# Attention with queries and keys made transposed, split by GpSimd and placed by on-chip transfers

## What was changed

The projections make queries and keys transposed: channels on partitions, first halves of all heads in one tile, second halves in another, 512 tokens wide, in fp32. Bias and rotation factors are applied by VectorE in one instruction each, GpSimd adds the pairs, and the result goes to DRAM channel by channel. Attention loads a group's 64 query and 64 key rows into one tile; GpSimd splits it into three bf16 parts of 128 x 1024; 12 transfers within SBUF place the parts into the slots of three rotating buffers. There is one maximum for 1024 keys, negated as it is made. The output of the value products is stored unnormalised and transposed with its denominators, and one batch at a time is read back, multiplied by the reciprocals and stored again. The output projection uses the transposed context as it comes. The loops are unrolled.

```diff
+def qkv_rope(nc, xnT_d, wqk_d, bqk_d, wv_d, bv_d, cos_d, sin_d, qk_d, v_d):
+    N = 512
+    HALVES = T // N
+    BLOCKS = B * HALVES
+    UNITS = 2 * BLOCKS
+    NX, NO, NV = 4, 4, 3
...
+                for u in range(UNITS):
+                    i, w = u // 2, u % 2
+                    b, t0 = i // HALVES, i % HALVES * N
+                    act.wait_ge(turned_ready, FLOOR + u + 1)
+                    for two in range(2):
+                        act.dma_start(qk_d[b, w, :, two * 8:two * 8 + 8, t0:t0 + N], turned[u % NO][:, two, :]
+                                      ).then_inc(stored[u % NO], 16)
+                    if w == 1:
+                        act.wait_ge(v_ready, FLOOR + i + 1)
+                        act.dma_start(v_d[i * N:(i + 1) * N, :].rearrange("(t p) d -> p t d", p=P), v[i % NV][:]
+                                      ).then_inc(v_stored[i % NV], 16)
...
+                        for two in range(2):
+                            for k in range(KD):
+                                ins = pe.matmul(mm[w][:, two, :], wqk[:, k, 2 * w + two, :], xT[i % NX][:, k, :],
+                                                start=k == 0, stop=k == KD - 1)
+                        ins.then_inc(made, 1)
...
+                for u in range(UNITS):
+                    i, j = u // 2, u % 2
+                    dve.wait_ge(made, FLOOR + u + 1)
+                    if u >= 2:
+                        dve.wait_ge(turned_ready, FLOOR + u - 1)
+                    for two in range(2):
+                        bias = bqk[:, 2 * j + two:2 * j + two + 1]
+                        dve.scalar_tensor_tensor(by_cos[j][:, two, :], mm[j][:, two, :], bias, table(cos, u), ALU.add, ALU.mult)
+                        ins = dve.scalar_tensor_tensor(by_sin[j][:, two, :], mm[j][:, two, :], bias, table(sin, u),
+                                                       ALU.add, ALU.mult)
+                    ins.then_inc(multiplied, 1)
...
+                    pool.tensor_tensor(turned[u % NO][:, 0, :], by_cos[j][:, 0, :], by_sin[j][:, 1, :], ALU.subtract)
+                    pool.tensor_tensor(turned[u % NO][:, 1, :], by_sin[j][:, 0, :], by_cos[j][:, 1, :], ALU.add
+                                       ).then_inc(turned_ready, 1)
...
+    NB = 3
+    LEAD, TURN_AT = 6, 2
+    NO = 4
+    Q_SLOT = (0, 0, 0, 1, 1, 2)
+    K_SLOT = (0, 1, 2, 0, 1, 0)
...
+    def items_of(period):
+        later, own = [], []
+        if period + 2 < NG:
+            later = [("s", period + 2, u) for u in range(LEAD)]
+        if period + 1 < NG:
+            first = LEAD if period >= 0 else 0
+            own = [("s", period + 1, u) for u in range(first, WIDE)]
+            return own + later[:TURN_AT] + [("t", period + 1, 0)] + later[TURN_AT:]
+        return []
...
+        s = [st.ps(f"s{j}", [P, 2, 512]) for j in range(2)]
...
+                def slots_in(n):
+                    if n >= NB:
+                        sp.wait_ge(st_done, FLOOR + SINGLES * (n - NB + 1))
+                    sp.wait_ge(low_ready, FLOOR + n + 1)
+                    for slot in range(S6):
+                        for w, (dst, part) in enumerate(((QT, Q_SLOT), (KT, K_SLOT))):
+                            src = parts[part[slot]][n % 2][w * GW:(w + 1) * GW, :]
+                            sp.dma_start(dst[n % NB][slot * HD:(slot + 1) * HD, :, :],
+                                         src).then_inc(qk_in[n % NB], 16)
...
+                def context_out(half):
+                    g, c = half // 2, half % 2
+                    cols = slice(c * 512, c * 512 + 512)
+                    sp.wait_ge(o_evac, FLOOR + half + 1)
+                    for h in range(HG):
+                        r = (g % G * HG + h) * HD
+                        sp.dma_start(ctxT_d[g // G, r:r + HD, cols], osb[half % NO][32 * h:32 * h + HD, :]
+                                     ).then_inc(stored[half % NO], 16)
+                        sp.dma_start(den_d[g // G, g % G * HG + h:g % G * HG + h + 1, cols],
+                                     osb[half % NO][32 * h + HD:32 * h + HD + 1, :]).then_inc(stored[half % NO], 16)
+                def sums_in(b):
+                    for half in range(8 * b + 4, 8 * b + 8):
+                        sp.wait_ge(stored[half % NO], FLOOR + 16 * 2 * HG * (half // NO + 1))
+                    sp.dma_start(den[:], spread(den_d, b)).then_inc(den_in, 16)
+                def inverse_out(b):
+                    sp.wait_ge(inverted, FLOOR + b + 1)
+                    sp.dma_start(spread(rden_d, b), den[:]).then_inc(r_stored, 16)
+                def rows_in(b):
+                    sp.wait_ge(r_stored, FLOOR + 16 * (b + 1))
+                    if b >= 1:
+                        sp.wait_ge(ctx_stored, FLOOR + 16 * b)
+                    for k in range(KD):
+                        sp.dma_start(rb[:, k, :], rden_d[b, k * 8:(k + 1) * 8, :].rearrange(
+                            "h (a t) -> h a t", a=1).broadcast_to([8, HD, T])).then_inc(r_in, 16)
+                    sp.dma_start(num[:], ctxT_d[b].rearrange("(k p) t -> p k t", p=P)).then_inc(num_in, 16)
+                def context_back(b):
+                    sp.wait_ge(divided, FLOOR + b + 1)
+                    sp.dma_start(ctxT_d[b].rearrange("(k p) t -> p k t", p=P), num[:]).then_inc(ctx_stored, 16)
...
+                def place_max(n):
+                    pool.wait_ge(aug_dve, FLOOR + 2 * n + 1)
+                    for h in (2, 3):
+                        pool.tensor_copy(QT[n % NB][96:P, h, :], QT[n % NB][96:P, 0, :]).then_inc(aug_pool, 1)
+                def split(n):
+                    j = n % 2
+                    pool.wait_ge(q_in[j], FLOOR + 32 * (n // 2 + 1))
+                    if n >= 2:
+                        pool.wait_ge(qk_in[(n - 2) % NB], FLOOR + 16 * 2 * S6 * ((n - 2) // NB + 1))
+                    pool.tensor_copy(hi[j][:], qin[j][:]).then_inc(hi_ready, 1)
+                    pool.wait_ge(hi_ready, FLOOR + n + 1)
+                    pool.tensor_tensor(rest[:], qin[j][:], hi[j][:], ALU.subtract).then_inc(rest_ready, 1)
+                    pool.wait_ge(rest_ready, FLOOR + n + 1)
+                    pool.tensor_copy(mid[j][:], rest[:]).then_inc(mid_ready, 1)
+                    pool.wait_ge(mid_ready, FLOOR + n + 1)
+                    pool.tensor_tensor(low[j][:], rest[:], mid[j][:], ALU.subtract).then_inc(low_ready, 1)
+                def divide(b):
+                    pool.wait_ge(r_in, FLOOR + 32 * (b + 1))
+                    pool.wait_ge(num_in, FLOOR + 16 * (b + 1))
+                    pool.tensor_tensor(num[:], num[:], rb[:], ALU.mult).then_inc(divided, 1)
...
+                def score(item, halves=(0, 1)):
+                    kind, n, u = item
+                    i = nth[item]
+                    if i >= 2 and 0 in halves:
+                        pe.wait_ge(freed, FLOOR + i - 1)
+                    if kind == "t":
+                        pe.wait_ge(naug_ready, FLOOR + n + 1)
+                        trb = s[i % 2][:, 0, :].bitcast(BF16)
+                        for t in range(NT):
+                            ins = pe.transpose(trb[96:P, t * P:(t + 1) * P], naug[:, t, :], identb[:])
+                    else:
+                        h, t = u // NT, u % NT
+                        if u == 0 and 0 in halves:
+                            pe.wait_ge(qk_in[n % NB], FLOOR + 16 * 2 * S6 * (n // NB + 1))
+                        for c in halves:
+                            ins = pe.matmul(s[i % 2][:, c, :], QT[n % NB][0:ROWS, h, t * P:(t + 1) * P],
+                                            KT[n % NB][0:ROWS, h, c * 512:(c + 1) * 512], start=True, stop=True)
+                    if 1 in halves:
+                        ins.then_inc(scored, 1)
...
+                for g in range(NG):
+                    todo = items_of(g)
+                    for k in range(SINGLES):
+                        score_T(g, k)
+                        if todo:
+                            score(todo[0], (k % 2,))
+                            if k % 2 == 1:
+                                todo.pop(0)
+                                if todo and todo[0][0] == "t":
+                                    score(todo.pop(0))
+                        if k % HG == HG - 1:
+                            if before is not None and before[2] == k // HG % 2:
+                                times_v(*before)
+                                before = (before[0], before[1], 1) if before[2] == 0 else None
+                            if k % (2 * HG) == 2 * HG - 1:
+                                before = (g, k // (2 * HG), 0)
...
+                def evacuate(half):
+                    act.wait_ge(pv_done, FLOOR + STEPS * (half + 1))
+                    if half >= NO:
+                        act.wait_ge(stored[half % NO], FLOOR + 16 * 2 * HG * (half // NO))
+                    act.activation(osb[half % NO][:], o[:], ACT.Copy).then_inc(o_evac, 1)
...
+                def take_max(item):
```

(236 more changed lines are left out.)

453 lines of the change are left out of this document (147 added, 306 removed).

## The program it belongs to

```python
def _L0_attn_ref(x, Wq, bq, Wk, bk, Wv, bv, Wo, bo):
    def proj(W, b):
        return (x @ W + b).reshape(B, T, NUM_HEADS, HEAD_DIM).transpose(0, 2, 1, 3)
    q = _rope(proj(Wq, bq))
    k = _rope(proj(Wk, bk))
    v = proj(Wv, bv)
    scores = jnp.einsum('bhqd,bhkd->bhqk', q, k) / jnp.sqrt(jnp.asarray(HEAD_DIM, dtype=x.dtype))
    attn = jax.nn.softmax(scores, axis=-1)
    ctx = jnp.einsum('bhqk,bhkd->bhqd', attn, v)
    ctx = ctx.transpose(0, 2, 1, 3).reshape(B, T, D_MODEL)
    return ctx @ Wo + bo

x = L0_attn_x
x = x + _L0_attn_ref(_layernorm(x, axis=-1), L0_attn_Wq, ...)
...
```

## The kernel as it stood

| | us |
|---|---|
| median of three runs (5752.02 to 5757.44) | 5754.93 |
| profiled execution, its own time | 5762.14 |
| profiled execution, span | 5760.3 |
| TensorE busy | 4983.9 (87%) |
| VectorE busy | 3617.0 (63%) |
| ScalarE busy | 2337.1 (41%) |
| GpSimd busy | 1395.1 (24%) |
| stretch with the output projection, 2122 to 2216 us | 94.0, DMA share 0.86 |

### One profiled run, no edit

One profiled execution on the slowest core, in us unless ns is written; L12 is line 12 of the kernel. 1 busy time (PEld: TensorE's weight loads), 2 busy tenths in 40 slices (PEclk: granted clock), 3 DMA queues, 4 the chain that ended last, 5 costly groups with the idle time before them and its releaser, 6 DMA issues. The chain is left out here.

```text
span 5760.3 us, 89991 instructions
## 1 busy us (share of the span) xinstructions
PE 4983.9 (87%) x30524; PEld 3338.5 (58%) x30716; DVE 3617.0 (63%) x5388; ACT 2337.1 (41%) x3637; POOL 1395.1 (24%) x1247
## 2 busy tenths in 40 slices
PE   5889999999999985399998478776599999989999
PEld 3433333333333334388887234333599999988888
DVE  7878888888788864511111487786566777654443
ACT  1057777777777752022222333332222222223333
POOL 3822222222222211044443001010132333320000
PEclk9979999999999997599999588787699999999999
DMA  5500000000000029133332601112944554445453
GB/s 201 181 14 22 15 22 15 22 21 16 22 15 22 16 74 312 57 85 71 60 72 38 232 29 58 35 53 67 314 97 97 111 97 97 97 99 211 177 181 132
DMA packets 487590, 512.21 MB, mean 89 GB/s; under 512 B 58336, under 2 KB 445408, under 8 KB 478944
## 3 DMA queue, kind: packets, MB, share of 16 engines
q1 hardware_dynamic: 277856, 316.99, 17.3%
q10 hardware_dynamic: 184960, 159.40, 11.1%
q0 software_dynamic: 24576, 33.57, 3.6%
HBM read 291.65 MB, written 218.23 MB: 89 GB/s over the span
## 5 line engine op out<-in xcount | busy, mean ns | idle before, releaser
L662 DVE TENSOR_REDUCE att_mx<-att_s 128x1 f32<-128x512 f32 x2112 | 1307.6, 683 | 150.8 <-PE att_s L542 146.9
L643 ACT ACTIVATE att_pt<-att_sT 128x512 f32<-128x512 f32 x2048 | 1079.1, 599 | 437.0 <-PE att_sT L571 271.3
L542 PE MATMUL att_s<-att_KT,att_QT 96*128 96x512 bf16 x2112 | 823.9, 393 | 36.9 <-DVE att_mx L662 15.4
L571 PE MATMUL att_sT<-att_QT,att_KT 128*128 128x512 bf16 x1856 | 684.1, 386 | 22.6 <-ACT att_pt L643 17.2
L542 PEld LDWEIGHTS att_s<-att_KT,att_QT 96*128 96x128 bf16 x2112 | 207.0, 98 | 621.3 <-DVE att_mx L662 469.5
L583 PE MATMUL att_o<-att_pt,att_va 128*32 128x512 f32 x4096 | 544.4, 604 | 6.6 <-DVE att_osb L717 6.6
L1694 POOL TENSOR_TENSOR sl_lg<-sl_lg,sl_sm 128x512 f32<-128x512 f32 x256 | 319.6, 1269 | 885.0 <-DVE sl_sm L1832 885.0
L1705 PE MATMUL sl_lp<-sl_phi,sl_xT 128*128 (+1 forms) x4160 | 490.9, 277 | 36.9 <-DMA sl_xT<-xnT 23.3
L1705 PEld LDWEIGHTS sl_lp<-sl_phi,sl_xT 128*128 128x128 f32 x4160 | 478.2, 193 | 43.9 <-issue 43.9
L1945 PE MATMUL cb_op<-cb_y,cb_exT 128*128 128x256 f32 x2048 | 485.5, 380 | 0.0
L1743 PE MATMUL sl_acc<-sl_lg,sl_xn 128*128 128x128 f32 x4096 | 478.3, 275 | 0.0
(11 more groups left out here) (221 smaller groups left out, 7295.6 us busy)
## 6 DMA issues: line engine op xcount, KB each, us to landing
lg<-sl_raw ACTq DMA_DIRECT2D x128, 512.0 KB
cb_ex<-lg SPq DMA_DIRECT2D x64, 1024.0 KB, 8.1
xnT<-n_xnT ACTq DMA_DIRECT2D x64, 512.0 KB, 5.7
n_x<-x SPq DMA_DIRECT2D x27, 1024.0 KB, 11.3
att_gin<-qkv SPq DMA_DIRECT2D x34, 768.0 KB
qkv<-qkv_y ACTq DMA_DIRECT2D x64, 384.0 KB, 2.3
xn<-n_xn ACTq DMA_DIRECT2D x24, 1024.0 KB, 9.8
sl_w<-in_L_ffn_W SPq DMA_DIRECT2D x68, 256.0 KB
```

The source lines that it names most:

```text
L542: pe.matmul(s1[:, u % 3, :], QT[par][0:ROWS, h, t * P:(t + 1) * P], KT[par][0:ROWS, h, c * 512:(c + 1) * 512], start=True, stop=True).then ...
L571: pe.matmul(sT[:, idx % 3, :], KT[par][:, h, kt * P:(kt + 1) * P], QT[par][:, h, s // 4 * 512:(s // 4 + 1) * 512], start=True, stop=True). ...
L643: act.activation(pt[:, (s % 2) * HG + h, c], sT[:, k % 3, :], ACT.Exp, scale=HD ** -0.5).then_inc(exp_done, 1)
L662: dve.tensor_reduce(mx2[:, t, h, c:c + 1], s1[:, u % 3, :], AX.X, ALU.max).then_inc(maxed, 1)
```

## Expected

TensorE was taken to set the attention groups' pace, VectorE close behind. From 5755 us: 237 less for shorter groups, 6 less for unused scores, 25 more for the last division, 10 less for projections: 5527, predicted as 5525, range 5450 to 5610.

## Timing with the edit

Run time went down by 4.1%.

The changed kernel takes 5518.09 us (median of four runs, 5504.30 to 5523.98) against 5755.03 us before, in the same runs: ratio 0.9585, 95% interval 0.9567 to 0.9604. That is 237 us less. The profiled execution has a span of 5502.5 us and was the fastest of the four.

What follows compares the result with a forecast made beforehand.

Steps and rivals of the forecast that it cites:

- The group's length: Attention loop, group of four heads: 16 stretches of 2.84 us plus maxima transposes and waits, 47.9 us against 55.3, saving 237 us.
- the predicted 6 us less: End of the attention loop: the last group no longer makes scores nobody uses, some 6 us gained.
- The price of eight transposes: TensorE in attention: a stretch between value products takes 3.51 us with eight query or key part transposes, 2.84 without.
- the 0.7 us that were set aside for turning the maxima: TensorE, each attention group: eight transposes of the maxima stay, 0.7 us added as the difference of the two stretches.
- The waits: TensorE, each attention group: some 1.8 us for waits around placing the maxima and freeing the one output bank.
- VectorE and ScalarE below TensorE: Attention group: VectorE some 41 us, with 32 maxima of about 1.21 us; ScalarE 38.3 us of exponentials; both fit below TensorE.
- a rival taken up afterwards: Attention loop, follow-up rival: VectorE was the real limit and its wide maxima made the gain; no chance given.
- Ends: Outside the loop's steady part: last batch's division adds about 25 us, projections 10 us better, first group similar in length.
- The way to slower: Attention: 1024-wide score tiles stall TensorE each maximum, serial slot transfers hold a group at 57 us: about 5820 us, chance 0.04.

## Looking back

### Why the prediction was right

The prediction was 5525 us, range 5450 to 5610, faster with chance 0.94; measured were 5518.09 us.

**Main cause: TensorE paced the attention loop, and the change took work and waits from TensorE.** The loop, from the first transposed score product to the last value product, shrank by 257.9 us (1773.2 to 1515.3). Three pieces of it were shown by putting each back alone into the changed kernel. With eight times eight bf16 transposes per group put back on TensorE, and nothing else, the loop was 108.9 us longer and the kernel took 5628.98 us. With the scores that are made ahead at a group's end taken away, all work staying, the loop was 81.6 us longer (5587.32 us), since TensorE then waits 2.7 us between groups for the maxima to be split (84.0 us in 31 waits, against 37.4 in the changed kernel) and runs at half clock for a while after most of these waits, an estimated 30 us. With 512-wide maxima put back in place of the 1024-wide ones, it was 24.9 us longer (5539.00 us). Together 215 us; that they add up was not tried. The remaining 43 us were not tried alone. Two things that the change also takes away are candidates: the eight fp32 context transposes per group, of which a set of four is 0.65 us long in the trace of before, so an estimated 42 us in 32 groups without TensorE's waits for their evacuation (27.3 us), and the plain scores of one group that nobody uses (2112 score products in the trace of before, 2048 in after), 64 products 0.22 us apart, an estimated 14 us. These are more than 43 us, so how they share it stays open.

**The group's length.** Predicted: 16 stretches of 2.84 us from one set of value products to the next, without transposes, some 2.5 us for the transposed maxima and waits, 47.9 us in all, against 55.3. Measured: stretches of 2.84 us, and 47.4 us a group over the whole loop. (Between 1000 and 1500 us it is 48.0; both of the long waits of the last section fall into this window.) The last group, which no longer makes scores nobody uses, takes 40.3 us from its first exponential (1817.27 us) to the last value product, near the predicted 6 us less.

**The price of eight transposes was mis-sized.** The prediction took it as 0.67 us, the difference between a stretch with them (3.51 us) and one without (2.84). The longer stretch also held a fifth plain score product (five against four), and the transposes themselves hold TensorE for 0.44 us. The sum did not suffer, because it started from the stretch without transposes; the 0.7 us that were set aside for turning the maxima were too much by a quarter microsecond a group. The prediction thus gave the transposes too large a part of the gain and the boundary between two groups too small a one: in the trace of before, 13.4 us pass there between score products, for 2.9 us in after. The clock's part in it, seen when the scores made ahead were taken away, was no term of the prediction.

**The waits.** Predicted were some 1.8 us a group for placing the maxima and for freeing the single output bank. The listed waits are 46.2 us in the loop, 1.5 us a group, 37.4 us of them for the split maxima; none is for the output bank. The 1.8 us had been worked out from no row.

**VectorE and ScalarE below TensorE.** A 1024-wide maximum was put at 1.21 us from rows of 512 and 2048; it takes 1219 ns. VectorE was busy for 1242.28 us, 40 us a group against some 41 predicted. That the wide maxima were needed for the gain, a rival taken up afterwards, is refuted by the 5539.00 us above, and by the kernel before with seven of eight part transposes left out and its narrow maxima kept: 5671.25 us against 5745.06 in the same session, and its loop was 83.7 us shorter, 85% of the 99 us of TensorE time that were removed.

**Ends.** Predicted: 25 us more for the last batch's division, 10 us less for the projections, neither worked out from rows, and a first group as long as before. Measured: from the last value product to the first product of the output projection 42.4 us against 19.3, so 23.1 more. The first transposed scores start 6.5 us earlier (348.8 to 342.3), and the output projection, first product to last sum, takes 69.5 us against 72.3: 9.3 less in all. Only 4.1 of these belong to the projections, though: attention's first load goes out 1.3 us earlier (269.23 to 267.93), and the other 5.2 us come from the first group. That the sum of both came out near 10 is luck. In the profiled execution the stages from the experts on, which the change leaves alone, took 12.8 us less, and this execution was the fastest of four; that part is not of the change.

**The way to slower.** It needed score tiles that stall TensorE at each maximum and slot transfers that hold a group up. TensorE waited 2.7 us in total for a free score tile in the loop, in four waits behind GpSimd's multiply, and for a slot transfer only once, 38.0 us ahead of the first group.

### What to carry to other kernels

Where one engine is busy for most of a loop, as TensorE was for 93% here, count the loop in its start-to-start times, and check that two stretches that are compared hold the same products. Moving layout work from TensorE to transfers that are issued groups ahead paid in full here: with the transposes alone put back the loop grew by all of their TensorE time. At a boundary between groups, put other work between a reduction and the product that needs its result: that order alone was worth 82 us of the loop here, the wider reduction 25. When you price such a wait, look at the clock behind it: here the waits were some 47 of the 82 us.

### What the hardware showed that was not expected

GpSimd's multiply of a batch, 128 x 2048 elements in SBUF, can hold up a small VectorE operation until it ends. From the timeline of after:

```profile
1274.63 0.20 DVE L752 CAST att_naug<-att_nmx 128x32 bf16<-128x32 f32 x1
1274.80 4.50 POOL L599 TENSOR_TENSOR att_num<-att_num,att_rb 128x2048 f32<-128x2048 f32 x1 [31.34 <-DMA att_num<-ctxT]
1274.87 4.48 DVE L753 TENSOR_TENSOR att_nrest<-att_nmx,att_naug 128x32 f32<-128x32 f32 x1
...
1279.73 2.35 DVE L743 TENSOR_REDUCE att_nmx<-att_s 128x1 f32<-128x1024 f32 x2
...
1281.01 0.72 PE L647 MATMUL att_s<-att_identb,att_naug 128*32 128x128 bf16 x5 [5.15 <-DVE att_nmx L743]
```

The subtraction that takes 0.19 us elsewhere lasts 4.48 us and ends with GpSimd's operation. In another batch it is the cast, with a single SBUF input, that lasts 4.48 us. In the other four of the six multiplies before the last group it is a copy of 32 x 1024 bf16 within SBUF, which takes 1.57 to 2.79 us instead of 0.42 and then lets TensorE wait 0.2 to 1.4 us for a free score tile:

```profile
1664.56 4.53 POOL L599 TENSOR_TENSOR att_num<-att_num,att_rb 128x2048 f32<-128x2048 f32 x1 [33.17 <-DMA att_num<-ctxT]
1666.59 2.79 DVE L768 COPY att_QT<-att_QT 32x1024 bf16<-32x1024 bf16 x1
1670.70 0.39 PE L653 MATMUL att_s<-att_KT,att_QT 96*128 96x512 bf16 x1 [1.41 <-DVE att_nmx L743]
```

The maxima, read from PSUM, keep their 1.2 us beside the same multiply (two in 2.35 us from 709.76 us on, while GpSimd works from 709.74 to 714.26). The Trainium skill, SBUF — State Buffer, section "Who interferes with whom", says that a VectorE instruction with two SBUF inputs contends with a GpSimd instruction that reads SBUF, and that in a two-port mode whoever issues first holds the shared ports for the whole instruction while the other is blocked. This trace agrees for the subtraction, which has two SBUF inputs and began 0.07 us after GpSimd's multiply: it took 4.48 us.

The wait has a second cost. TensorE had stood for 5.15 us, and the granted clock was 0.50 of full speed from 1281 to 1283 us and 0.51 from 1283 to 1285, its 1.2 GHz level; transposes and value products ran longer there (0.72 us for five transposes, against 0.45 at 1041.47 us), and the clock was 1.00 again from 1285 to 1290 us:

```profile
1281.00:1283.00 2.00, 1.99 (x16) 1.01 (x16) 1.82 (x3) 0.00 (x0) 0.03 (x1) 0.50 0.00 0
1283.00:1285.00 2.00, 2.00 (x8) 0.50 (x5) 0.38 (x1) 0.60 (x1) 2.00 (x2) 0.51 0.02 4
1285.00:1290.00 5.00, 5.00 (x31) 1.38 (x30) 4.14 (x4) 3.64 (x7) 4.71 (x5) 1.00 0.02 3
```

Leaving these multiplies out of the loop gave back 16.9 us: TensorE's waits fell by 11.2 us (46.2 to 35.0), and most of the rest fits the clock, which without them is at half only at the loop's start and near 1792 us.
